# Context rows normalised two batches ahead, kept once in DRAM and turned by the DMA

**Profiler page.** The page is one execution under the profiler, slowest core; times in us unless marked ns, Lnnn a source line. Parts: engine busy times, 40 slices in busy tenths (PEclk is TensorE's granted clock), DMA queues, the critical chain, the costliest instruction groups (busy, mean ns, idle before and its releaser), DMA issues. The chain is left out here.

```text
span 2259.4 us, 36359 instructions
## 1 busy us (share of the span) xinstructions
PE 2007.5 (89%) x10794; PEld 1081.3 (48%) x10794; DVE 1696.8 (75%) x4252; ACT 1364.0 (60%) x2461; POOL 567.7 (25%) x584
## 2 busy tenths in 40 slices
PE   6699999999999999889587899999999999997745
PEld 5254545454545455433355354454545454544543
DVE  5789797978788887589556877778686868775456
ACT  3377676767666666554222687868686867776302
POOL 3434333333333332069101102111111111120100
PEclk9799999999999999989888899999999999999867
DMA  2211111111110100023103011111111111000000
GB/s 77 77 47 46 47 46 46 46 46 46 46 59 33 61 31 32 13 98 118 37 1 106 5 47 57 35 34 35 34 35 34 35 34 41 28 31 17 1 10 10
DMA packets 40896, 95.07 MB, mean 42 GB/s; under 512 B 11436, under 2 KB 26776, under 8 KB 40760
## 3 DMA queue, kind: packets, MB, share of 16 engines
q1 hardware_dynamic: 40760, 93.61, 12.0%
HBM read 65.15 MB, written 27.92 MB: 41 GB/s over the span
## 5 line engine op out<-in xcount | busy, mean ns | idle before, releaser
L1063 DVE TENSOR_TENSOR x_p_lo<-x_psum,x_p_hi 128x512 f16<-128x512 f32 (+2 forms) x896 | 606.1, 683 | 198.5 <-ACT x_psum L854 157.0
L853 ACT ACTIVATE x_p_hi<-x_psum 128x512 f16<-128x512 f32 (+2 forms) x480 | 288.0, 600 | 267.4 <-PE x_psum L696 265.6
L853 ACT ACTIVATE x_p_hi<-x_psum,x_bcol 128x512 f16<-128x512 f32 (+1 forms) x416 | 292.2, 702 | 104.1 <-PE x_psum L696 101.8
L716 PE MATMUL x_psum<-x_p_hi,x_x_both 128*128 128x512 f16 (+1 forms) x832 | 316.6, 381 | 41.4 <-DVE x_p_lo L1063 41.2
L694 PE MATMUL x_psum<-x_q,x_xT_both 128*128 128x512 f16 x832 | 318.0, 382 | 6.5 <-DMA x_q<-x_shift_rows 6.5
L695 PE MATMUL x_psum<-x_q,x_xT_both 128*128 128x512 f16 x832 | 316.8, 381 | 0.0
L696 PE MATMUL x_psum<-x_q,x_xT_both 128*128 128x512 f16 x832 | 316.6, 381 | 0.0
L718 PE MATMUL x_psum<-x_p_hi,x_x_both 128*128 128x512 f16 (+1 forms) x832 | 315.5, 379 | 0.0
L717 PE MATMUL x_psum<-x_p_lo,x_x_both 128*128 128x512 f16 (+1 forms) x832 | 315.5, 379 | 0.0
L854 ACT ACTIVATE x_psum<-x_psum 128x512 f32<-128x512 f32 (+2 forms) x480 | 287.5, 599 | 0.6
L769 PE MATMUL x_psum<-x_xT_both,x_q 128*128 128x512 f16 (+2 forms) x1024 | 268.2, 340 | 18.4 <-DVE x_mx L1009 6.4
(11 more groups left out here) (431 smaller groups left out, 3080.3 us busy)
## 6 DMA issues: line engine op xcount, KB each, us to landing
context_rows<-x_x_both SPq DMA_DIRECT2D x16, 832.0 KB, 3.5
context_cols<-x_xT_both SPq DMA_DIRECT2D x16, 832.0 KB, 4.3
x_xT_both<-context_cols SPq DMA_DIRECT2D x16, 832.0 KB, 4.5
x_x_both<-context_rows SPq DMA_DIRECT2D x16, 832.0 KB, 6.2
x_raw<-in_ctx SPq DMA_DIRECT2D x16, 768.0 KB
ssm_c_row<-ssm_bc_rows SPq DMA_DIRECT2D x16, 512.0 KB, 4.2
ssm_b_wide<-ssm_bc_rows SPq DMA_DIRECT2D x7, 512.0 KB, 3.5
x_mrow<-in_mask_BxS_bk SPq DMA_DIRECT2D x16, 200.1 KB
```

Of the source, the lines that this page charges most:

```text
L716: pe.matmul(out, v_hi, p_hi[r][rows, :], start=start, stop=False)
L853: act.activation(p_hi[r][rows, :], score[r][rows, :], ACT.Exp, scale=SCORE_UNIT, **bias).then_inc(p_hi_ready, 1)
L1063: v.tensor_tensor(p_lo[r][rows, :], score[r][rows, :], p_hi[r][rows, :], ALU.subtract).then_inc(p_lo_ready, 1)
```

**Old kernel.**

| | us |
|---|---|
| median of three runs | 2267.29 (2265.46 to 2267.47) |
| the profiled execution's own time | 2261.15 |
| its span in the trace | 2259.4 |
| TensorE busy (share of the span) | 2007.5 (89%) |
| VectorE busy | 1696.8 (75%) |
| ScalarE busy | 1364.0 (60%) |
| GpSimd busy | 567.7 (25%) |
| mean granted TensorE clock, in parts of full speed | 0.954 |

**Reference program.**

```
B, L, D = 16, 64, 128          # batches, latents, model width; context rows S = 1601
xn = layernorm(ctx) * w1 + b1
ln = layernorm(latents) * w2 + b2
q = ln @ Wq                    # 16 heads of 64
k, v = split(concat([xn, ln]) @ Wkv)
logits = (q * scale) @ (k * scale).T          # the second attention masks context rows
out = softmax(logits) @ v @ Wo
```

**Change tried.** The first attention now writes the two fp16 halves of a batch's rows to a buffer of their own (x16), two batches ahead, and stores them in DRAM once. Both attentions load the rows from there, and the columns by a DMA that transposes the same rows. The "x" items on TensorE, ScalarE and VectorE are gone, and so is the DRAM copy of the columns; the order of items in the first attention is that of the masked one. The query products take fp16 halves in three matmuls in place of one f32 matmul, and the scale of the queries moves into the copies behind them. The preparation of each attention turns the latents early and makes the halves of qk on ScalarE and VectorE. At places where TensorE waits, in all stages, short runs of matmuls on the identity are put in (keep_clock).

```diff
 
+def keep_clock(pe, bank, ident, n):
+    for _ in range(n):
+        pe.matmul(bank[:, 0:P], ident[:, :], ident[:, :], start=True, stop=True)
...
         def kept(n):
-            return (kept_rows[bass.ds(n, 1), :, :, :, :].rearrange("o p s j d -> (o p) s j d"),
-                    kept_cols[bass.ds(n, 1), :, :, :].rearrange("o p s k -> (o p) s k"))
+            return kept_rows[bass.ds(n, 1), :, :, :, :].rearrange("o p s j d -> (o p) s j d")
 
         def load_x(sp, n, par):
-            sp.dma_start(x_both[par][:, :, :, :], kept(n)[0]).then_inc(x_kept[par], 16)
+            sp.dma_start(x_both[par][:, :, :, :], kept(n)).then_inc(x_kept[par], 16)
 
         def load_xT(sp, n, par):
-            sp.dma_start(xT_both[par][:, :, :], kept(n)[1]).then_inc(xT_kept[par], 16)
-
-        def store_x(sp, n, par):
-            sp.dma_start(kept(n)[0], x_both[par][:, :, :, :]).then_inc(x_kept[par], 16)
-
-        def store_xT(sp, n, par):
-            sp.dma_start(kept(n)[1], xT_both[par][:, :, :]).then_inc(xT_kept[par], 16)
+            rows = kept_rows[bass.ds(n, 1), :, :, :, :].rearrange("o p s j d -> (o p) (s j d)")
+            sp.dma_start(xT_both[par][:, :, :].rearrange("p s (j k) -> p (s j) k", k=P), rows, transpose=True).then_inc(xT_kept[par], 16)
+        def store_x(sp, n):
+            wait_alone(sp, x16_ready, n + 1)
+            sp.dma_start(kept(n), x16[:, :, :, :]).then_inc(x_stored, 16)
+            wait_alone(sp, x_stored, 16 * (n + 1))
+        def wait_alone(eng, sem, value):
+            if not isinstance(value, int):
+                value = eng.to_reg(value)
+                eng.wait_ge(prep_done, 1)
+            eng.wait_ge(sem, value)
+        def halves(pool, n):
+            if not (isinstance(n, int) and n == 0):
+                wait_alone(pool, x_stored, 16 * n)
+            wait_alone(pool, xt_ready, n + 1)
+            pool.tensor_copy(x16[:, 0, :, :], xt[:, :, :]).then_inc(x_hi_ready, 1)
+            wait_alone(pool, x_hi_ready, n + 1)
+            pool.tensor_tensor(x16[:, 1, :, :], xt[:, :, :], x16[:, 0, :, :], ALU.subtract).then_inc(x16_ready, 1)
...
                             load_x(sp, k, k)
                     else:
                         load_raw(sp, 1, 1, 0)
+                        store_x(sp, 0)
+                        load_xT(sp, 0, 0)
+                        load_x(sp, 0, 0)
...
+                    keep_clock(pe, slot_psum[3], ident, 24 if masked else 10)
-                        ins = pe.transpose(slot_psum[0][:, t * P:(t + 1) * P], lat[:, t, :], ident[:, :])
-                    ins.then_inc(prep_ready, 1)
+                    item(LAT, [(1, lat[:, t, :], ident[:, :]) for t in range(NT)])
...
+                        elif n in halved:
+                            act.wait_ge(prep_ready, n + 1)
+                            k = halved[n] - 1
+                            act.activation(heads_of(qk_hi[k // 2], 8 * (k % 2)), by_heads(n), ACT.Copy).then_inc(qk_hi_ready, 1)
...
+                        elif n in halved:
+                            k = halved[n] - 1
+                            v.wait_ge(qk_hi_ready, k + 1)
+                            v.tensor_tensor(heads_of(qk_lo[k // 2], 8 * (k % 2)), by_heads(n), heads_of(qk_hi[k // 2], 8 * (k % 2)),
+                                            ALU.subtract).then_inc(qk_lo_ready, 1)
...
@@ -463,14 +535,13 @@
     AHEAD = 3
     HOLD = 1
     TURN_BY = LAST - AHEAD - HOLD - 1
-    PAUSE = ((0, 1), (1, 0)) if masked else ((1, 1), (0, 0))
-    LEAD = (2, 0) if masked else (0, 0)
-    LATER_AT = (1, 2, 4, 6) if masked else (1, 2, 6, 8)
+    PAUSE = ((0, 1), (1, 0))
+    LEAD = (2, 0)
+    LATER_AT = (1, 2, 4, 6)
     LATER_PARTS = len(LATER_AT)
-    X_ITEMS, X_PARTS = (0, 0) if masked else (2, 4)
-    HI_PARTS = 8 + X_PARTS
+    HI_PARTS = 8
     Q_ITEMS, OUT_ITEMS = 4, 3
...
@@ -661,20 +722,18 @@
                         sp.wait_ge(xt_ready, at.b + 1)
                         load_raw(sp, at.b + 2, at.par, at.i + 1)
                 if at.has_next:
+                    rows(at)
+                if at.has_next2:
                     if not masked:
-                        keep(at)
-                    rows(at)
-                if masked and at.has_next2:
-                    sp.wait_ge(s_ready, at.half + 2 * KT)
+                        store_x(sp, at.b + 2)
+                    wait_alone(sp, s_ready, at.half + 2 * KT)
+                    sp.wait_ge(held["prep_done"], 1)
                     load_xT(sp, at.b + 2, at.par)
-                    sp.wait_ge(pv_done, at.half + 2 * KT)
+                    wait_alone(sp, pv_done, at.half + 2 * KT)
+                    sp.wait_ge(held["prep_done"], 1)
                     load_x(sp, at.b + 2, at.par)
 
...
@@ -734,30 +790,22 @@
                     if n is not None:
                         pe.wait_ge(aux_free, n)
 
-                if kind == "x":
-                    if a == 0:
-                        pe.wait_ge(xt_ready, at.n + 1)
-                    for bank in range(2):
-                        free(bank)
-                        for j in range(8 * a + 4 * bank, min(8 * a + 4 * bank + 4, KT)):
-                            ins = pe.transpose(aux[:, (j % 8) * P:(j % 8 + 1) * P], xt[:, j, :], ident[:, :])
-                        ins.then_inc(aux_ready, 1)
-                    return
                 if kind == "q":
                     for bank in range(2):
                         free(bank)
                         for k in range(H // 4):
                             h = (a % 2) * (H // 2) + bank * (H // 4) + k
-                            ins = pe.matmul(aux[:, 512 * bank + k * P:512 * bank + (k + 1) * P], (qk_c, qk_l)[a // 2][:, h, :],
-                                            lnT[:, bass.ds(at.n * L, 2 * L)], start=True, stop=True)
+                            out, s, pair = aux[:, 512 * bank + k * P:512 * bank + (k + 1) * P], a // 2, bass.ds(at.n * L, 2 * L)
+                            pe.matmul(out, qk_hi[s][:, h, :], lnT_hi[:, pair], start=True, stop=False)
+                            pe.matmul(out, qk_hi[s][:, h, :], lnT_lo[:, pair], start=False, stop=False)
+                            ins = pe.matmul(out, qk_lo[s][:, h, :], lnT_hi[:, pair], start=False, stop=True)
                         ins.then_inc(aux_ready, 1)
                     return
                 if kind == "max":
                     if a == 0:
 
-                        pe.wait_ge(hi_ready, at.n * HI_PARTS + (HI_PARTS if at.npar == 0 else 4 + X_PARTS))
-                        if masked:
-                            pe.wait_ge(xT_kept[at.npar], (at.ni + 1) * 16)
+                        pe.wait_ge(hi_ready, at.n * HI_PARTS + (HI_PARTS if at.npar == 0 else 4))
+                        pe.wait_ge(xT_kept[at.npar], (at.ni + 1) * 16)
                     if a == NC_ and at.npar == 1:
                         pe.wait_ge(hi_ready, (at.n + 1) * HI_PARTS)
                     lhs = q_hi[0][at.npar][:, a // 2, :]
...
@@ -774,6 +822,8 @@
                     return
                 free(1)
                 if kind == "turn":
+                    if isinstance(at, Pre):
+                        keep_clock(pe, aux[:, 512:1024], ident, 14)
...
@@ -817,24 +868,18 @@
 
 
                 kind, a = item
-                if kind not in ("x", "q"):
+                if kind != "q":
                     return
-                if kind == "q" and a == 0 and not isinstance(at, Pre):
+                if a == 0 and not isinstance(at, Pre):
                     act.wait_ge(later_q_used, LATER_PARTS * (at.i + 1))
                     if not at.first:
                         act.wait_ge(sum_steps, at.i * SUM_STEPS)
-                if kind == "x" and a == 0 and not (isinstance(at.ni, int) and at.ni == 0):
-                    act.wait_ge(xT_kept[at.npar], at.ni * 16)
                 for bank in range(2):
                     act.wait_ge(aux_ready, at.ready(item, bank))
-                    if kind == "q":
-                        later, src = queries_part(a, bank, at.place(item), later_q, 1)
-                        act.activation(later, src, ACT.Copy)
-                        high, src = queries_part(a, bank, at.place(item), q_hi, 0)
-                        act.activation(high, src, ACT.Copy).then_inc(hi_ready, 1)
-                    else:
-                        high, src = keys_part(a, bank, at.place(item), xT_hi[at.npar])
-                        act.activation(high, src, ACT.Copy).then_inc(hi_ready, 1)
+                    later, src = queries_part(a, bank, at.place(item), later_q, 1)
+                    act.activation(later, src, ACT.Copy, scale=Q_UNIT)
+                    high, src = queries_part(a, bank, at.place(item), q_hi, 0)
+                    act.activation(high, src, ACT.Copy, scale=Q_UNIT).then_inc(hi_ready, 1)
 
             def later_high(s, half):
 
...
@@ -936,29 +972,23 @@
                     pool.wait_ge(once, 1)
                     mask(0, 0, 0)
                 else:
```

(190 more changed lines are left out.)

47 lines of the change are left out of this document (19 added, 28 removed).

**Estimate beforehand.** The prediction took TensorE to set the pace in both attention stages. Savings of 37 us (masked order), 10 us (query products) and 17 us (preparation and clock-holding matmuls) gave 2267 − 64 = 2203 us, range 2160 to 2245.

**Effect.** The kernel now needs 1.7% more time.

The changed kernel takes 2303.93 us, median of four runs (2299.59 to 2308.99), against 2266.55 us for the kernel before in the same comparison: 1.0166 times as long, 95% interval 1.0143 to 1.0189. The profiled execution took 2302.35 us, its span is 2300.6 us.

The account below looks back on a forecast made before the run.

Parts of the forecast that it names:

- the masked one's order, and so its 51.8 us a batch: First attention: following the masked attention's order, it would take 51.8 us a batch too, −2.3 us x 16 = −37 us.
- everything around TensorE have slack on average: Both attention stages: TensorE sets the pace; VectorE at 84%, ScalarE 68% and DMA 12% have slack on average.
- 37 us for the 13 transposes a batch and their halving: First attention: dropping 13 context transposes, ScalarE copies, VectorE subtractions and the column store saves 37 us over 16 batches.
- 10 us, 0.3 us a batch in both attentions: Query products, 32 batches: three fp16 matmuls replacing f32 on TensorE's path save 0.3 us a batch, −10 us.
- the joined preparation and the matmuls in TensorE's idle places at −17 us: Preparation run twice, plus idle-time matmuls that hold the clock: −17 us together, priced by no row.
- The rival for slower: Batch ends: turned load taking 25 us against 15 us slack stalls some 30 batches, about 2500 us; chance of slower 0.16.

**Why the prediction was wrong.**

The forecast was 2203 us (2160 to 2245), faster; the kernel took 2303.93 us, 1.66% longer than before. The main cause: in the first attention the load of the raw context, for the batch two ahead, came to stand on SyncE behind the chain at the end of the batch (shift rows, store, wait for the store, turned load, row load), and in the DMA engines behind that chain's two big loads. VectorE takes its statistics from that raw context at the head of each batch and works in order, so it stood 105.4 us in 14 waits, and TensorE with it. Moving that one load ahead of the chain, and nothing else, gave 2190.54 us and took the wait away.

- **The forecast gave the first attention the masked one's order, and so its 51.8 us a batch.** This is the step that failed. The masked attention has no raw context to load and no statistics to take. The prediction weighed the statistics as work for VectorE, and not the load that they wait for: the order of transfers was carried over with one more transfer, whose place in the queue was not looked at. Measured were 912.5 us for 16 batches, 57.0 us each. With the raw load early it was 797.4 us, 49.8 us each, so the gain that was forecast was there and was more than given back.
- **The forecast let everything around TensorE have slack on average.** True of busy shares (VectorE 84%, DMA 12%), and of no use here: for 10 us around the end of a batch the DMA engines were 98% busy, while their share over the stage was 0.20. The raw load had almost no slack even before: it left 1.3 us after the shift rows, and VectorE already waited 6.7 us for it in all.
- **The forecast took 37 us for the 13 transposes a batch and their halving, which leave the first attention.** The runs agree with it in size: with the raw load early the first attention is 56.7 us shorter than before. The masked one, which never had the transposes, is 12.7 us shorter in the changed kernel and 9.2 us with the raw load early; 44 to 48 us remain. The forecast took the two attentions before to be 2.3 us a batch apart, from counts of records; cut at their steps they were 53.4 and 50.5 us a batch, 2.9 apart. No run put the transposes back, so the share of each piece that left is not shown.
- **The forecast took 10 us, 0.3 us a batch in both attentions, for query products in three fp16 matmuls in place of one in f32.** Probably too little: the masked attention fell from 807.5 to 794.8 us, 0.8 us a batch (0.6 with the raw load early). No other work on TensorE was removed there, and its busy time fell by 13.0 us while its idle time stayed. No run put the products back alone.
- **The forecast put the joined preparation and the matmuls in TensorE's idle places at −17 us, without a row behind it.** Too much: measured outside the attentions were +5.7 before the first score, −6.4 between, −3.8 behind, −4.5 us together. What each of the two did was not taken apart.
- **The rival for slower was that the turned load comes late.** It had the direction, and a load that comes late at the end of a batch, but the wrong load. The turned one lands in 5.6 us against 4.5 us for the plain one of before, and with the raw load early TensorE waited 0.3 us for it in 800 us. A run with the columns left unturned (seven eighths of the bytes) and the raw load early took 2188.33 us, the same within the intervals. Turning had a small part in the wait for the raw context: without the early load, unturned columns took 2282.73 us, 21 us less than the changed kernel, with an eighth of the bytes left out. The Trainium skill, page "Advanced Engine Details and Errata", section X-Bar Transpose (TRN2), has it that "TRN2 transpose DMAs are as fast as regular DMAs"; here the turned load took a quarter longer to land, 5.6 against 4.5 us, and the measurement decides.
- **The waits cost more than their length.** The early load gave back 113 us where VectorE had waited 105.4. In the wait looked at, from 440 to 451 us, the granted clock fell to 0.50, its lower level, and the mean from 420 to 880 us was 0.94 where it had been 1.00; with the wait gone it was 1.00 again. In the first attention the changed kernel's TensorE stood idle 92 us longer than with the early load, and was busy 22.9 us longer with as many matmuls. The wait thus cost TensorE some 92 us, and the lower clock most likely the other 23.

**What to carry to other kernels.**

When an order of work is taken over from a sibling stage, list the transfers that only one of the two has, and for each ask what stands before it on its issuing queue, and which in-order engine will stand before its data. SyncE issued in program order here: with a store, a wait and two loads put ahead of it, the unrelated raw load left 10.7 us after the shift rows in place of 1.3, though the DMA engines were 20% busy on average. Of two ways to cure the wait, issuing the load earlier gave 113 us and reading it later 56 us, probably because the reader's engine had other work in the later place.

**What the runs showed of the hardware.**

A DMA that transposes 832 KB holds the issuing queue for 3.25 to 7.79 us (median 3.46), where a plain load of the same size in the kernel before holds it 0.35 us in the median. Its packets are small: those under 512 bytes rose from 11,436 to 118,700 in the changed kernel, with 32 turned loads.

A plain load of 127 partitions ran on one DMA engine of 16 (DMA share 0.06) and kept the loads behind it waiting, while 112 partitions landed in 5.3 us. The Trainium skill, page "DMA: Bandwidth & Descriptors", section "Why a DMA increments its semaphore by 16 and not by 1", says that the number of engines is the largest up to 16 that divides the sizes of the slowest dimension, one for 127 partitions; the trace agrees, with the share of 0.06. The changed kernel with its columns loaded that way took 2749.15 us, and 2282.73 us with 112 partitions.
